# Attention in half steps, with maxima and sums moved by DMA, and a shorter routing mask

## The diff under test

In the attention a step is made of two like halves: two scores, one double product for the maxima, and the weighted sums of half of the queries. Row maxima are transposed on VectorE in blocks of 32 x 32 and placed by DMA through a scratch in HBM; sums are spread over partitions by DMA, inverted on GpSimd, sent through HBM and back as a full tile, and multiplied there; the output is stored by feature. The bias of V is added in the project stage. The loads of a unit come in bands over its chunks, the values under a semaphore of their own, and the loop covers four units. In the mix stage the output arrives by feature, so its transposes and copies go, and the routing mask is made by one comparison and one product.

```diff
 # TensorE, one step
-                                scores(n, t, 0, *nxt)
-                                scores(n, t, 1, *nxt)
-                                max_scores(*best, 0)
-                                scores(n, t, 2, *nxt)
-                                max_scores(*best, 1, (1, 0))
-                                scores(n, t, 3, *nxt)
-                                if t == 0:
-                                    pe.wait_ge(o_out, n + 1)
-                                weighted(n, s, t)
+                            scores(up, r, t, 0, *nxt)
+                            scores(up, r, t, 1, *nxt)
+                            max_scores(*best, 0)
+                            if t == 0:
+                                pe.wait_ge(o_out, n + 1)
+                                if c == 0:
+                                    pe.wait_ge(v_in[s], 16 * (up * (LU // 2) + uu // 2 + 1))
+                            weighted(up, r, s, t, 0)
+                            scores(up, r, t, 2, *nxt)
+                            scores(up, r, t, 3, *nxt)
+                            max_scores(*best, 1)
+                            weighted(up, r, s, t, 1)
...
-                        last = nc.tensor.matmul(ps_o[32 * j:32 * j + 32, :], vs[s][:, t, 32 * j:32 * j + 32], prob[t % 2][:, j, :],
-                                                start=(t == 0), stop=(t == KT - 1), tile_position=(0, 32 * j), skip_group_check=True)
+                        last = nc.tensor.matmul(ps_o[32 * j:32 * j + 32, q0:q1], vs[s][:, t, 32 * j:32 * j + 32], prob[t % 2][:, j, q0:q1],
+                                                start=(t == 0 and half == 0), stop=(t == KT - 1), tile_position=(0, 32 * j), skip_group_check=True)
...
-                def max_rows(n):
-                    bank = into(n, "rows", T_ROWS)
-                    for s in range(SUB):
-                        last = nc.tensor.transpose(bank[0:2 * HPG, s * P:(s + 1) * P], nparts[:, s, :, :]..., keep["ident"][:, :])
-                def sums_by_token(n, bank):
-                    for s in range(SUB):
-                        last = nc.tensor.transpose(bank[:, s * P:(s + 1) * P], osum[:, s * P:(s + 1) * P], keep["ident"][:, :])
 # VectorE
+                def turn(n):
+                    dve.wait_ge(turned_out, 16 * n)
+                    dve.wait_ge(neg_cut, n + 1)
+                    nc.vector.transpose(nturned[:, :], nparts[:, :, :, :].rearrange("p j e s -> p (j e s)").bitcast(F32)).then_inc(turned, 1)
 # GpSimd
+                    pool.wait_ge(sums_in, 16 * HPG * (n + 1))
+                    nc.gpsimd.tensor_tensor(total[:, :], total[:, :], minus[:, :], ALU.pow).then_inc(inverted, 1)
+                    pool.wait_ge(weight_in, 16 * HPG * (n + 1))
+                    pool.wait_ge(o_stored[r], 16 * HPG * m)
+                    nc.gpsimd.tensor_tensor(onorm[r][:, :], osum[:, :], weight[:, :], ALU.mult).then_inc(norm_done, 1)
 # SyncE, one chunk
+                            shift_sums(n)
+                            spread_weights(n, c % 2)
+                            if c < 2:
+                                load_band((u + 1) % UNITS, 1 - s, 2 * c)
+                            elif c == 2:
+                                load_values((u + 1) % UNITS, 1 - s)
+                            store_rows(n, c % 2)
+                            store_max(n + 1, (c + 1) % 2, s if c < QC - 1 else 1 - s, (c + 1) % QC)
+                            if c == 0:
+                                load_band((u + 1) % UNITS, 1 - s, 1)
 # mix, VectorE (the comparison now stands behind the indices)
-                    for k in range(2):
-                        for s in range(SUB):
-                            nc.vector.tensor_scalar(pick[:, k, s, :], iota[:, :], ixf[:, s, k:k + 1], wt[:, k, s:s + 1], ALU.is_equal, ALU.mult)
+                    nc.vector.tensor_tensor(pick[...], iota[...].to_broadcast([P, 2, SUB, E0]), ixf[...].to_broadcast([P, 2, SUB, E0]), ALU.is_equal)
+                    nc.vector.tensor_tensor(pick[...], pick[...], wt[...].to_broadcast([P, 2, SUB, E0]), ALU.mult)
 # mix, TensorE
-                    for k in range(KD):
-                        for s in range(SUB):
-                            o_tok = oin[h][:, s, :, :].rearrange("p g c -> p (g c)")[:, k * P:(k + 1) * P]
-                            last = nc.tensor.transpose(ps_t[k][:, s * P:(s + 1) * P], o_tok, keep["ident"][:, :])
```

More of the change, by code:

```diff
@@ L371, in v_columns @@
                         dve.wait_ge(v_stored[h], m * G * 16)
-                    nc.vector.tensor_copy(vaug[h][:, 2 * half:2 * half + 2, :, 0:HD],
-                                          ps_v[half][:, :, :].rearrange("p s (h e) -> p s h e", e=HD)).then_inc(v_out, 1)
+                    for s in range(2):
+                        last = nc.vector.tensor_tensor(vaug[h][:, 2 * half + s, :, 0:HD], ps_v[half][:, s, :].rearrange("p (h e) -> p h e", e=HD),
+                                                       bv[:, :].rearrange("p (h e) -> p h e", e=HD), ALU.add)
+                    last.then_inc(v_out, 1)
                 def second_part(i, g):
@@ L508, in attend_phase @@
         kq_in = [sem(f"kq_in{s}") for s in range(2)]
+        v_in = [sem(f"v_in{s}") for s in range(2)]
         ones_set = [sem(f"ones_set{s}") for s in range(2)]
@@ L517, in attend_phase, with bank_of, place @@
         NEXT = 2 * TILES - LEAD
-        T_SUMS, T_INV, T_ROWS = 2, 4, NEXT + 4
         assert TILES == KT
[L520 to L533, removed]
+        NLD = 4 * len(CUTS) + HPG
+        LU = 4
+        TURNS = UNITS // LU
+        CH = LU * QC
+        JOBS = HPG * KT
+        LOOP = CH * JOBS
+        def bank_of(k):
+            return (k + (LOOP % RING == 1 and k >= LOOP // 2)) % RING
+        def place(up, n, t, j):
+            k = (n * KT + t) * HPG + j
+            if up is None:
+                return j, bank_of(LOOP - HPG + j), 0
+            back = next(a for a in range(1, LOOP) if bank_of((k - a) % LOOP) == bank_of(k))
+            return HPG + up * LOOP + k, bank_of(k), back
         def tile(t):
@@ L561, in _ @@
                 nc.gpsimd.memset(ks[1][:, :, :].bitcast(F32), 1.0).then_inc(ones_set[1], 1)
-                nc.gpsimd.memset(blank[:, :, :], 0.0)
+                nc.gpsimd.memset(blank[:, :], 0.0)
                 pool.drain()
-                nc.gpsimd.memset(blank[:, :, 3 * D:ROW].bitcast(U32), 2 * N)
+                nc.gpsimd.memset(blank[:, 3 * D:ROW].bitcast(U32), 2 * N)
                 pool.drain()
                 cut_largest(0)
[L567 to L571, removed]
+                with loop(nc, pool, 0, TURNS) as up:
+                    for r in range(CH):
+                        n = up * CH + r
+                        nc.gpsimd.dma_start(d["buf"][ds(n * P, P), :], blank[:, :]).then_inc(cleared, 16)
+                        normalise(n, r % 2, up * (CH // 2) + r // 2)
@@ L589, in store_max @@
-                def store_max(s, c):
-                    for j in range(HPG):
-                        sp.dma_start(qs[s][j % 2 * 64 + MXR:j % 2 * 64 + MXR + 2, j // 2, c * T:(c + 1) * T].bitcast(F32), nrows[2 * j:2 * j + 2, :].bitcast(F32)).then_inc(max_in, 16)
+                    for dst, part, row in ((qs, CUTS[r][0], 0), (ks, CUTS[r][1], HPG * HD)):
+                        src = d["parts"][ds(g, 1), part, row:row + HPG * HD, ds(b * S, S)].rearrange("g (i a e) t -> a e (g i) t", a=2, e=HD)
+                        for a in range(2):
+                            sp.dma_start(dst[s][a * 64 + r * HD:a * 64 + (r + 1) * HD, :, :].bitcast(F32), src[a]).then_inc(kq_in[s], 16)
@@ new lines, in store_max @@
+                def store_max(n, r, s, c):
+                    wait_alone(sp, turned, n + 1, always)
+                    sp.dma_start(d["largest"][r].rearrange("k (w x) -> w k x", w=4), nturned[:, :]).then_inc(turned_out, 16)
+                    wait_alone(sp, turned_out, 16 * (n + 1), always)
+                    for j in range(HPG):
+                        row = j % 2 * 64 + MXR
+                        sp.dma_start(qs[s][row:row + 2, j // 2, c * T:(c + 1) * T].bitcast(F32),
+                                     d["largest"][r][j * 2 * SUB:(j + 1) * 2 * SUB, :].rearrange("(e s) q -> e (s q)", e=2)).then_inc(max_in, 16)
@@ L593, in _ @@
                 sp.wait_ge(ones_set[0], 1)
-                load(0, 0)
+                for r in range(len(CUTS)):
+                    load_band(0, 0, r)
+                load_values(0, 0)
                 sp.wait_ge(ones_set[1], 1)
[L596 to L603, removed]
+                store_max(0, 0, 0, 0)
@@ L604, in _ @@
+                with loop(nc, sp, 0, TURNS) as up:
+                    for uu in range(LU):
+                        s = uu % 2
+                        u = up * LU + uu
                         for c in range(QC):
                             n = u * QC + c
-                            wait_alone(sp, norm_done, n + 1, always)
```

(65 more changed lines are left out.)

182 lines of the change are left out of this document (77 added, 105 removed).

## What the kernel has to compute

```python
Q = lora_linear(x, Wq, bq, Aq, Bq).reshape(bsz, seq_len, 16, 16)   # K and V alike
scores = jnp.einsum('bqhd,bkhd->bhqk', Q, K) / np.sqrt(16)
slopes = 0.5 ** jnp.arange(16, dtype=jnp.float32)
pos = jnp.arange(seq_len, dtype=jnp.float32)
scores = scores + slopes[None, :, None, None] * (pos[None, :] - pos[:, None])
attn = jax.nn.softmax(scores, axis=-1)
out = jnp.einsum('bhqk,bkhd->bqhd', attn, V).reshape(bsz, seq_len, 256)
out = lora_linear(out, Wo, bo, Ao, Bo)
...
top_k_weights, top_k_indices = jax.lax.top_k(softmax(x @ router_w + router_b), 2)
top_k_weights = top_k_weights / jnp.sum(top_k_weights, axis=-1, keepdims=True)
routing_mask = zeros.at[b_idx, t_idx, top_k_indices].set(top_k_weights)
h1 = gelu(jnp.einsum('btd,nde->btne', x, W1) + b1)
output = jnp.sum((jnp.einsum('btne,nef->btnf', h1, W2) + b2) * routing_mask[..., None], axis=-2)
```

## Where the time went without the edit

| What | us |
|---|---|
| median of the timed runs | 5530.03 |
| the profiled execution's own time | 5538.16 |
| its span | 5536.6 |
| PE busy in the span | 5050.3 (91%) |
| DVE busy | 4260.3 (77%) |
| ACT busy | 3129.3 (57%) |
| POOL busy | 1234.6 (22%) |
| PE busy in 1200 to 2100 (attention) | 895.20 of 900 |
| DVE busy there | 794.55 |
| ACT busy there | 717.52 |

### One profiled run, no edit

How to read it: one execution, slowest core, us unless ns; L and a number is a source line. 1 busy time by engine, 2 the same in 40 slices (tenths; PEclk the granted TensorE clock), 3 DMA queues, 4 the chain that set the end, 5 groups by cost and what they waited for, 6 DMA issues and landing times. The chain is left out here.

```text
span 5536.6 us, 90370 instructions
## 1 busy us (share of the span) xinstructions
PE 5050.3 (91%) x27025; PEld 2717.2 (49%) x27025; DVE 4260.3 (77%) x6749; ACT 3129.3 (57%) x5877; POOL 1234.6 (22%) x959
## 2 busy tenths in 40 slices
PE   5849999999999999999999969996899999956998
PEld 3723333333333333333333357775565565645666
DVE  4757888888888888888888868887888888973000
ACT  1316777787777777777777723332454454432111
POOL 1310000000000000000000033333566666643222
PEclk8959999999999999999999989998899999856999
DMA  4950222022220222202222021112000000044443
GB/s 137 295 115 16 36 58 35 27 35 36 58 35 27 35 36 58 35 27 35 36 58 35 4 74 46 46 46 66 14 19 26 18 19 26 18 146 143 148 145 102
DMA packets 226889, 327.80 MB, mean 59 GB/s; under 512 B 58515, under 2 KB 176526, under 8 KB 216696
## 3 DMA queue, kind: packets, MB, share of 16 engines
q1 hardware_dynamic: 214300, 264.56, 20.2%
q0 software_dynamic: 12224, 58.43, 2.9%
HBM read 195.90 MB, written 134.59 MB: 60 GB/s over the span
## 5 line engine op out<-in xcount | busy, mean ns | idle before, releaser
L672 DVE TENSOR_REDUCE at_mxp<-at_ps_m 128x2 f32<-128x1024 f32 x2098 | 2463.5, 1220 | 345.0 <-PE at_ps_m L731 339.4
L622 ACT ACTIVATE at_prob<-at_ps_s 128x512 f32<-128x512 f32 x4100 | 2115.3, 602 | 482.9 <-PE at_ps_s L721 481.1
L721 PE MATMUL at_ps_s<-at_qs,at_ks 51*128 51x512 f32 x4100 | 1434.8, 474 | 12.7 <-ACT at_prob L622 2.0
L721 PEld LDWEIGHTS at_ps_s<-at_qs,at_ks 51*128 51x128 f32 x4100 | 571.7, 184 | 1259.2 <-ACT at_prob L622 1123.7
L739 PE MATMUL at_ps_o<-at_prob,at_vs 128*32 128x512 f32 x8192 | 1096.0, 607 | 0.0
L731 PE MATMUL at_ps_m<-at_ks,at_qs 49*128 49x512 f32 x4196 | 954.1, 427 | 82.8 <-DMA at_vs<-t_v 52.1
L556 POOL TENSOR_TENSOR at_onorm<-at_otok,at_rec 128x256 f32<-128x256 f32 x65 | 40.3, 620 | 2245.3 <-DVE at_rec L687 2245.3
L731 PEld LDWEIGHTS at_ps_m<-at_ks,at_qs 49*128 49x128 f32 x4196 | 423.6, 188 | 171.6 <-DVE at_mxp L672 83.0
L2326 ACT ACTIVATE ex_hid<-ex_ps_h,ex_b 128x512 f32<-128x512 f32 x128 | 88.0, 687 | 388.9 <-PE ex_ps_h L2342 380.7
L739 PEld LDWEIGHTS at_ps_o<-at_prob,at_vs 128*32 128x32 f32 x8192 | 161.4, 108 | 256.3 <-ACT at_prob L622 189.5
L1517 DVE SCALAR_TENSOR_TENSOR sc_cv<-sc_xc,sc_conv_w,sc_cv 128x512 f32<-128x512 f32 x255 | 265.9, 1074 | 21.2 <-issue 7.1
(11 more groups left out here) (310 smaller groups left out, 6245.6 us busy)
## 6 DMA issues: line engine op xcount, KB each, us to landing
t_parts<-pr_parts SPq DMA_DIRECT2D x64, 512.0 KB
ex_w<-in_fw SPq DMA_DIRECT2D x32, 1024.0 KB
at_qs<-t_parts SPq DMA_DIRECT2D x102, 256.0 KB
at_ks<-t_parts SPq DMA_DIRECT2D x102, 256.0 KB
t_buf<-at_blank POOLq DMA_DIRECT2D x8, 3076.0 KB, 9.2
at_vs<-t_v SPq DMA_DIRECT2D x17, 1024.0 KB
ex_rest<-t_buf SPq DMA_DIRECT2D x16, 1026.0 KB
t_v<-pr_vaug SPq DMA_DIRECT2D x64, 256.0 KB, 4.7
```

The costliest lines, as they stand in the source:

```text
L622: nc.scalar.activation(prob[0 if n is None else (t + 1) % 2][:, j, :], bank[:, :], ACT.Exp).then_inc(s_read, 1)
L672: nc.vector.tensor_reduce(out[:, s4, k + i, 2 * pair:2 * pair + 2], ps_m[i][:, :, :], AX.X, ALU.max).then_inc(mx_read, 1)
L721: nc.tensor.matmul(bank[:, :], ks[s][a:a + QROWS, j // 2, t1 * P:(t1 + 1) * P], qs[s][a:a + QROWS, j // 2, c * T:(c + 1) * T], start=True, ...
```

## Forecast, written ahead of the run

It took the attention step to be bound by a loop of TensorE and VectorE, staying about as long. From 5530 us it took 65 us for attention and 15 us for the mix: 5450 us, range 5340 to 5570.

## Timing with the edit

Faster: a run takes 3.0% less time than it did.

The changed kernel takes 5370.24 us, the median of four runs (5359.79 to 5383.93), against 5531.45 us for the kernel before (four runs, 5528.84 to 5538.87). The ratio is 0.9702 with a 95% interval of 0.969 to 0.9714: it is faster by 3%, 161 us.

A forecast was written before the change was run, and what follows sets the result against it.

The forecast's parts named there:

- faster was right: Whole kernel: the change makes it faster, chance 0.74, against 0.05 for within 0.2% and 0.21 for slower.
- The step stays about 2.61 us, 2.54 to 2.68.: Attention step after the change: twice a pair of scores, a pair of maxima and half a weighted sum, 2.54 to 2.68 us.
- losses at the chunk ends: Attention: a small loss at chunk ends, for which the 85 us from transposes was put at about 65 us.
- The step is a loop of TensorE and VectorE; the waits that the even order removes are paid back by a second switch.: Attention step: reductions need 2 x 1.22 us, TensorE's order the rest; a second switch between product kinds offsets removed waits.
- The transposes cost 1.3 us a chunk, 85 us.: Attention: transposes of row maxima and sums leave TensorE, saving 1.3 us a chunk, 85 us over 64 chunks.
- The new transfers stay off the path.: Attention: transfers of sums, inverses and maxima have most of a chunk to land in and delay nothing.
- The mix gives 15 us.: Mix: eight small vector operations (18.1 us over 11 chunks) and 1.0 us of transposes go; 15 us for 16 chunks.
- Some 10 us more at the ends, some 10 less at the start.: Attention: new stage ends add some 10 us once; maxima not waiting for the values at the start save some 10 us.

## Afterwards

### Why the prediction was wrong

The time, 5370 us, fell within the wide range of 5340 to 5570 us, and faster was right, but the gain was 161 us where 80 were forecast: twice as much. That the miss was no larger is luck: the attention gained 138 us more than forecast, while the mix fell 32 us short and the other stages lost 20. **The main cause of the measured outcome** is the attention, 202.6 us shorter. Its step fell from 2.61 to 2.49 us (16 steps in each of 64 chunks), its chunk from 43.1 to 39.95 us, because the even order lets TensorE run without waiting for ScalarE, the transposes are gone, and the loads in parts keep TensorE from pausing. The runs price these: with the old order put back in the changed kernel the time was 5470.1 us, so the order is worth 100 us there; with the kernel before and the new order alone the time was 5541.5 us, no gain; with the loads in parts beside it, 5406.4 us; with maxima and sums moved by DMA as well, which is the change, 5370.2 us, in spite of a loss in the mix.

- *"The step stays about 2.61 us, 2.54 to 2.68."* This is the step that failed, and by size. It took a pair of scores as 0.34 us, the last product before a weighted sum as 0.43 us, half a weighted sum as 0.50 to 0.57 us. The changed kernel shows 0.34, 0.33 and 0.57. So the term that was mis-sized is the last pair before a weighted sum, 0.43 us where 0.33 was measured. The 0.43 was read from score 3 of the old order, a lone product that had just waited for its bank; a pair of products that hadn't waited holds TensorE 0.10 us less. That the wait made it dear is shown by the kernel before with exponentials of half the length: there the same lone product, its wait mostly gone, held TensorE 0.33 us in the median. From the middle of the forecast, 2.61 us, this takes 2 x 0.10 us, and the halved weighted sum, at the dear end of its bounds, gives back 0.07: 2.48 us. The 0.12 us between 2.61 and the measured 2.49 are 123 us over 1,024 steps, nearly all of the 138 us by which the attention's gain (65 forecast, 203 measured) was missed; the other 15 are of the 20 us that the forecast held back for losses at the chunk ends. The Trainium skill (TensorEngine Tiling (Array Packing), Key Properties) says that changing the tiling mode drains the engine. The trace agrees in kind: in the middle of the old step a pair holds TensorE 0.23 us (2005.09 to 2005.32 us in the kernel before), while the pair right behind a weighted sum holds it 0.34 us, and the pair right ahead of one 0.33. The forecast's sum had these switches already.
- *"The step is a loop of TensorE and VectorE; the waits that the even order removes are paid back by a second switch."* The loop had a third engine, and the waits are not wholly paid back. The old step was a ring through ScalarE: score 0 started at 2004.75 us, its exponential ran from 2005.28 to 2005.88, score 3, which needs that bank of the three, started at 2005.93, the weighted sum at 2006.36 and held TensorE 1.00 us: 2.61 us. The exponential and the weight load of score 3, from the timeline of the kernel before:

```profile
2005.28 0.60 ACT L622 ACTIVATE at_prob<-at_ps_s 128x512 f32<-128x512 f32 x1 [0.58 <-PE at_ps_s L721]
2005.93 0.18 PEld L721 LDWEIGHTS at_ps_s<-at_qs,at_ks 51*128 51x128 f32 x1 [0.42 <-ACT at_prob L622]
```

  With exponentials of half the length the kernel before took 5378.9 us and 2.46 us a step, so ScalarE was in the ring. Put together from the distances above, the old order without the wait would take 0.34 + 0.23 + 0.24 + 0.33 + 1.00 = 2.14 us of TensorE, an estimate: the wait cost 0.47 us a step, and the even order pays back 0.34 of it, 0.20 for two more pairs beside a weighted sum and 0.14 for halving it. In the new order the bank is free when it is asked for, and VectorE's two reductions (2 x 1.22 us of 2.49) are nearly as long as the step; they would have been the next limit of the old order too, which went no lower than 2.46 us.
- *"The transposes cost 1.3 us a chunk, 85 us."* Right in size: with the new order and the loads in parts, taking them away shortened the attention from 2651.8 to 2581.5 us, 70 us or 1.1 us a chunk. With the old order put back in the changed kernel the chunk was 41.8 us, 16 x 2.61, so there the whole 1.3 us was gone.
- *Not seen: when the loads come.* The forecast held the order of the loads for nothing but 10 us at the start. It is a condition of the gain. With the order alone TensorE paused in 16 places of the attention, 41.2 us, and ran at half clock for about 181 us; the changed kernel with its loads in one stretch took 5571.2 us, 201 us more, of which waits for the row maxima are a part. The pauses look like late instructions. The profile shows nothing that TensorE waits for, and they come at other places of the program each time. 14 of the 16 lie in stretches with full DMA engines. At each of the 16 a 16 KB packet of the instruction queue ends 1.4 to 2.0 us before TensorE goes on. And the halved sums double TensorE's products for them from 8,192 to 16,384. No run changed the instructions alone, so this step is strongly supported, but not shown; that the loads in one stretch bring the pauses is shown. The Trainium skill (Runtime: NRT & Kernel Launch, section on instruction fetch mechanics) says that instructions come in blocks of 16 KiB by a DMA queue of the sequencer, and that the cost of crossing a block is mostly hidden. The profile of the kernel with the new order alone agrees on the size (4.69 MB in 286 packets on that queue, where the kernel before has 222 packets); the cost was mostly hidden only where the loads left room.
- *"The new transfers stay off the path."* Right as built, with little to spare: with the loads in one stretch the row maxima held TensorE up 5.9 to 8.6 us in eleven units of 16.
- *"The mix gives 15 us."* Wrong in sign: it lost 16.7 us. VectorE and TensorE got the work off as foreseen, but the transposes had filled the time of ScalarE's copy of the mask. Without them TensorE idles 0.66 us in each chunk, and behind 11 of 15 such waits its granted clock falls to 0.50, the level of 1.2 GHz, for 3.4 us or more. With eight idle transposes put there the mix took 583.5 us instead of 603.9, at a clock of 1.00, and the kernel 5335.4 us. The size was off too: chunks of the changed kernel whose clock stayed up took 36.4 to 36.7 us against 36.9 to 37.0 before, so at full clock the term would have been worth some 7 us, not 15. The Trainium skill (TensorE: Matmul & The Clock Gate, Part 1) says that the gate has these two levels and follows how busy the engine has been; the trace agrees. It did not need a long wait: the falls followed waits of 0.66 us behind four small transposes, while four of the same waits, and waits of 1.07 us at other places of the mix, left the clock at 1.00; why these differ is open.
- *"Some 10 us more at the ends, some 10 less at the start."* The end of the attention up to the mix's first accumulation is 9.4 us longer, as said. The start gained nothing: TensorE's wait for the first loads is 51.3 us where it was 52.1, so the values had cost less than 1 us of it, and the attention begins 5 us later (its first clearing of a bank at 311.4 us, before at 306.1), behind a project stage that now adds the bias of V.

### What to carry to other kernels

Read the cost of an instruction from a place where it hasn't just waited: here the same product held TensorE 0.43 us behind a wait and 0.33 us without one. Before work is taken off an engine whose clock depends on being busy, see what wait it covers; here a filler of eight transposes a chunk won 20 us where the saving had been put at 15. A tighter schedule needs a look at its bulk transfers: 4 MB in one stretch stood in the way of 4 KB and, by all signs, of instructions, which a slower schedule had forgiven.

### What the runs showed of the hardware

- A wait of 0.66 us of TensorE, behind a row of small transposes, was followed by 3.4 us or more at half clock in 11 cases of 15. Of 16 pauses of 1.4 to 4.3 us in the attention 14 were followed by 6.8 to 20.5 us at it (one of 2.88 us: 0.50 from about 1996 to 2010 us), and two, of 1.48 and 1.54 us, by none.
- Before each of these 16 pauses ended, a 16 KB packet of the instruction queue had landed, 1.4 to 2.0 us ahead.
- Halving the columns of the weighted sums (512 to 256, four heads side by side) took them from 1.00 to 0.57 us from start to the next product's start, not to 0.50, so two halves cost 0.14 us a step more than a whole.
- One product alone held TensorE 0.43 us where it had just waited for its bank, and 0.33 us (median) where it mostly hadn't.
- A power by GpSimd's ALU on 128 x 16 values took 2.9 us, more than its product of 128 x 512 (1.28 us).
